# Two narrow-head cross-attentions with V as the stationary operand, and negated maxima carried in the contraction

### Which function is being tuned?

```python
# layer 0, cross-attention: 16 heads of 16 columns (row mask: scores of a masked batch become -50)
scores = clip(einsum('bhsd,bhtd->bhst', q, k) / 4, -50, 50)
scores = where(attend, scores, -10000); scores = clip(scores, -50, 50)
ctx = einsum('bhst,bhtd->bhsd', softmax(scores), v)
delta = layernorm(residual_scale * (ctx @ Wo.T + bo)) * ln_gamma + ln_beta
# layer 2, cross-attention: 32 query heads of 8 columns, 8 groups of keys and values
qh = (q @ Wq.T) -> 32 heads; kh = (k @ Wk.T) -> 8 groups; vh = (v @ Wv.T) -> 8 groups
kh, vh = repeat(kh, 4), repeat(vh, 4)
attn = softmax(einsum('bhqd,bhkd->bhqk', qh, kh) / sqrt(8))
out = einsum('bhqk,bhkd->bhqd', attn, vh) @ Wfc.T + bfc
# others: layer 0 quantised MLP, layer 1 attention with 16 heads of 128 and a 32-expert layer,
# layer 2 4-bit MLP, layer 3 decayed scan, a 16-expert layer
```

### Which lines change?

In `l2x` the products run in another form. Query and key weights are padded on GpSimd once. The keys of each group are put in a 128-row operand with zeros elsewhere, and with two rows of ones beside them (`kexp`, eight VectorE operations). A first set of eight score products serves only the maxima. These are transposed, added to the query operand as rows that meet the rows of ones, and a second set of eight products gives the transposed scores already lowered by their maxima. One exponential per eighth follows. V, with a column of ones for the sums, is the stationary operand against 512 columns of probabilities, writing to rows 32j of a bank. ScalarE copies that output and TensorE turns it back. In layer 0 the exponential comes first, out of PSUM, and the clip after it in SBUF at exp(-50) and exp(50). V is stationary there too, and the same copy and transposes follow. The PACE tables and the memory of the operands change with it.

```diff
 PE, layer 0:
-                    pe.wait_ge(st("l0x_exp", p), nth(i, 4, j))
-                    for h in range(4 * j, 4 * j + 4):
-                        ins = mm(b[0][:, h * 17:(h + 1) * 17], [(w.big1[:, h * P:(h + 1) * P], w.va[:, h, :])])
+                    pe.wait_ge(st("l0x_clip", p), nth(i, 4, j))
+                    for n in range(4):
+                        h, k = 4 * j + n, j * 512 + n * P
+                        ins = pe.matmul(b[0][32 * n:32 * n + 17, j * P:(j + 1) * P], w.va[:, h, 0:17],
+                                        w.big1[:, k:k + P], start=True, stop=True)
...
+                for j in range(4):
+                    ins = pe.transpose(b[1][:, j * P:(j + 1) * P], w.big2[:, 512 + j * P:512 + (j + 1) * P], ident[:])
 PE, l2x:
-                             [(wq2[:, c, m * P:(m + 1) * P], w.hT[:, c, :]) for c in range(DC)])
+                for r in range(4):
+                    ins = mm(b[1][:, r * P:(r + 1) * P], [(wqp2[:, c, r, :], w.hT[:, c, :]) for c in range(DC)])
...
-                    mm(b[u % 2][:], [(w.qT[:, u // 4, :], big[:, (u % 4) * 512:(u % 4 + 1) * 512])])\
-                        ins = pe.transpose(b[PT_BANK][:, r * P:(r + 1) * P], w.big2[:, k:k + P], ident[:])
-                        ins = mm(b[O_BANK][:, h * 8:(h + 1) * 8], [(w.big2[:, k:k + P], w.v[:, u * 8:(u + 1) * 8])])
+                for k in range(8):
...
+                    ins = pe.matmul(b[j][:], w.big2[:, r * P:(r + 1) * P],
+                                    kexp[p][:, half:half + 4, :], start=True, stop=True)
...
+                for r in range(4):
+                    ins = pe.transpose(b[0][:, r * P:(r + 1) * P], w.big2[:, 512 + r * P:512 + (r + 1) * P], ident[:])
...
+                def scores(f):
+                    g = 2 * (f % 4) + f // 4
...
+                    pe.matmul(b[EXP_BANK[f % 2]][:], kexp[p][:, g, :], w.big2[:, 0:512], start=True, stop=True)\
...
+                def values(f):
...
+                    ins = pe.matmul(b[2 + f // 4][32 * j:32 * j + 9, :], w.v[:, g * 32:g * 32 + 9],
+                                    (w.big0, w.big1)[f // 4][:, j * 512:(j + 1) * 512], start=True, stop=True)
...
+                def back(a):
...
+                        ins = pe.transpose(b[2 + a][:, r * P:(r + 1) * P], w.big2[:, k:k + P], ident[:])
 ACT, l2x:
-                    for r in range(4):
-                        k = (u % 2) * 512 + r * P
-                        ins = act.activation(w.big2[:, k:k + P], b[u % 2][:, r * P:(r + 1) * P], ACT.Exp,
-                                             bias=w.nm[:, u % 2, r:r + 1], accum_out=w.den[:, 4 * u + r:4 * u + r + 1])
+                    act.activation((w.big0, w.big1)[f // 4][:, (f % 4) * 512:(f % 4 + 1) * 512], b[EXP_BANK[f % 2]][:], ACT.Exp)\
+                        .then_inc(st("gqa_exp", p), 1)
 DVE, l2x:
-                expand_keys(dve, w, 0).then_inc(st("cross_wide0", p), 1)
-                dve.tensor_copy(w.big2[:, k:k + 512], b[PT_BANK][:]).then_inc(st("gqa_pTs", p), 1)
+                for g in range(8):
+                    ins = dve.tensor_scalar(kexp[p][:, g, :], b[3][:, 0:P], ksel[:, g:g + 1], ksel[:, 8 + g:9 + g], ALU.mult, ALU.add)
...
+                dve.tensor_tensor(w.big2[:, 0:512], w.big2[:, 0:512], b[0][:], ALU.add).then_inc(st("cross_wide1", p), 1)
 POOL, l2x:
-                expand_keys(pool, W[p], 1).then_inc(st("cross_wide1", p), 1)
```

More of the change, by code:

```diff
@@ L49 @@
+        front1=(3.69, 9.21, 26.72, 31.41, 36.82, 76.89, 81.31, 88.56, 90.36, 92.15, 93.28),
+        back0=(74, 78.57, 147.18),
+        back1=(48.08, 50.27, 106.97),
+        l2x0=(3.04,),
+        l2x1=(5.03,),
+        rest0=(3.25, 19.77, 24.39, 29.1),
+        rest1=(5.12, 32.17, 36.71, 41.36),
     ),
     pe=dict(
-        front0=(1.97, 8.54, 9.67, 14.97, 16.6, 17.84, 19.11, 20.07, 20.41, 21.03, 22.75, 24.36, 25.43, 49.28, 50.68,
-            70.47, 75.91, 76.93, 89.5, 90.57, 92.55, 94.46, 96.46),
@@ L53 @@
[L53 to L58, removed]
@@ new lines @@
+        front1=(0, 6.54, 7.55, 11.02, 12.07, 13.02, 14.01, 14.97, 15.3, 16.72, 17.05, 19.33, 21.2, 22.45, 48.11,
+            49.12, 69.14, 71.57, 73.03, 78.17, 80.88, 82.82, 84.73, 86.68),
+        back0=(1.5, 2.55, 7.36, 23.19, 23.72, 35.7, 36.24, 37.23, 44.27, 46.27, 46.81, 48.8, 50.74, 51.28, 53.27,
+            65.85, 69.29, 74.28, 81.7, 85.69, 87.66, 93.1, 98.51, 105.32, 107.29, 109.53, 111.94, 113.45,
+            122.46, 122.99, 125.46, 126, 126.99, 131.64, 133.64, 134.18, 136.17, 138.11, 138.65, 140.64, 141.65,
+            143.59, 148.53),
@@ new lines @@
+        back1=(0, 0.99, 4.31, 13.63, 14.17, 16.99, 17.53, 18.51, 24.84, 26.81, 27.35, 32.21, 34.14, 34.68, 39.34,
+            40.36, 42.3, 44.24, 52.29, 54.28, 56.23, 58.14, 60.05, 61.97, 63.91, 67.79, 68.78, 71.23, 80.17,
+            80.71, 83.18, 83.72, 84.7, 89.58, 91.55, 92.09, 95.02, 96.95, 97.49, 100.42, 101.44, 103.38, 109.26),
+        l2x0=(0, 5.46, 6.59, 9.57, 10.62, 11.58, 12.56, 13.52, 14.57, 15.58, 16.6, 19.56, 21.55, 22.54, 24.45,
+            25.44, 26.43, 26.48, 27.47, 27.52, 28.5, 28.56, 29.54, 30.56, 31.13, 32.12, 32.2, 33.18, 34.25,
+            36.25, 38.76, 40.05),
@@ L80 @@
[L80 to L83, removed]
+        front0=(4.15, 9.02, 16.87, 18.51, 19.48, 20.95, 23.95, 28.03, 51.79, 57.09, 59.91, 78.06, 93.97, 94.69,
+            98.39, 100.27, 102.27, 104.19),
+        front1=(1.64, 6.96, 12.22, 13.17, 14.16, 15.12, 17.84, 21.86, 48.53, 52.81, 55.63, 70.28, 79.23, 79.96,
+            85.63, 87.51, 89.31, 91.1),
@@ new lines @@
+        back0=(4.16, 5.71, 15.76, 17.32, 28.37, 32.06, 35.51, 39.19, 39.87, 41.22, 46.96, 47.97, 51.43, 52.44,
+            54.43, 82.48, 109.41, 110.7, 112.63, 116.66, 118.07, 121.08, 124.09, 127.13, 130.14, 130.81, 131.49,
+            134.5, 135.34, 138.8, 139.81, 141.8),
+        back1=(1.82, 3.38, 7.51, 9.07, 12.08, 15.09, 20.33, 23.34, 24.01, 24.69, 27.7, 31.38, 34.83, 38.52, 40.55,
+            53.12, 66, 68.93, 70.28, 74.43, 75.79, 78.79, 81.8, 84.84, 87.85, 88.53, 89.2, 92.24, 93.25, 97.64,
+            98.66, 101.59),
@@ new lines @@
+        back0=(4.63, 10.07, 13.48, 21.96, 31.53, 32.61, 38.37, 40.67, 44.38, 71.38, 77.12, 80.02, 87.81, 91.27,
+            95.17, 100.57, 109.41, 114.62, 116.26, 121.23, 124.24, 125.31, 128.13, 130.29, 134.65, 145.68,
+            147.98, 148.98),
+        back1=(3.08, 5.48, 7.79, 12.41, 15.76, 16.84, 19.65, 23.49, 27.85, 45.46, 48.84, 51.03, 56.38, 58.72,
+            61.07, 63.42, 66, 73.85, 75.48, 78.94, 81.95, 83.03, 85.84, 90.19, 93.64, 105.47, 107.74, 111.79),
+        l2x0=(0.9, 4.88, 5.31, 12.18, 12.98, 13.75, 14.52, 15.28, 16.05, 16.82, 17.76, 20.25, 31.28, 37.14, 41.21),
@@ L102 @@
+        l2x1=(2.89, 8.58, 8.95, 21.7, 24.6, 34.4, 35.41, 36.4, 37.92, 38.91, 40.2, 42.32, 51.94, 56.48, 59.49),
+        rest0=(1.2, 4.97, 5.37, 16.52, 20.56, 25.19, 32.02, 36.56),
+        rest1=(3.1, 7.44, 7.81, 28.95, 32.94, 37.48, 42.13, 43.07),
     ),
@@ L272, in build @@
         hid = [pairs[:, PARTS + k * 512:PARTS + (k + 1) * 512] for k in range(2, 4)]
-        wq2, wk2, wkx2, wv2, wo2 = take(DC, D), take(DC, 64), take(DC, D), take(DC, 64), take(DC, D)
+        wq2, wk2, wkp2, wv2, wo2 = take(DC, D), take(DC, 64), take(DC, P), take(DC, 64), take(DC, D)
+        wqp2 = take(DC, 4, P)
         bo2 = take(D)
+        kexp = [take(8, P) for _ in range(PAIR)]
         up_q, dn_q = take(DC, 1024, dt=I32), take(8, D, dt=I32)
@@ L642, in _ @@
             landed(pool, "l2x")
+            for n, t in enumerate((wqp2, wkp2)):
+                pool.memset(t, 0.0).then_inc(s("padded"), 1)
+                pool.wait_ge(s("padded"), n + 1)
             for c in range(DC):
-                pool.tensor_copy(wkx2[:, c, :].rearrange("p (g r d) -> p g r d", g=8, r=4),
-                                 wk2[:, c, :].rearrange("p (g d) -> p g d", g=8).unsqueeze(2).to_broadcast([P, 8, 4, 8]))\
-                    .then_inc(s("wkx2"), 1)
+                pool.tensor_copy(wkp2[:, c, :].rearrange("p (j n) -> p j n", j=4)[:, :, 0:16],
+                                 wk2[:, c, :].rearrange("p (j n) -> p j n", j=4)).then_inc(s("padded"), 1)
+                for r in range(4):
+                    ins = pool.tensor_copy(wqp2[:, c, r, :].rearrange("p (j g d) -> p j g d", j=4, g=4)[:, :, 0:2, :],
+                                           wq2[:, c, :].rearrange("p (j g r d) -> p j g r d", j=4, g=2, r=4)[:, :, :, r, :])
+                ins.then_inc(s("padded"), 1)
             def l2x(i, p):
@@ L956, in l2x @@
                 landed(pe, "l2x")
-                pe.wait_ge(s("wkx2"), 2)
+                pe.wait_ge(s("padded"), 6)
                 pe.wait_ge(st("ct", p), of_turn(i, 16, 16 * (TURNS + 1)))
-                for m in range(DC):
-                    ins = mm(b[3][:, m * P:(m + 1) * P],
-                             [(wkx2[:, c, m * P:(m + 1) * P], w.ct[:, c, :]) for c in range(DC)])
-                ins.then_inc(st("cross_k", p), 1)
```

(171 more changed lines are left out.)

99 lines of the change are left out of this document (36 added, 63 removed).

### Where does the old version spend its time?

One profiled execution on the slowest core, in us unless ns is written; L12 is line 12 of the kernel. 1 busy time (PEld: TensorE's weight loads), 2 busy tenths in 40 slices (PEclk: granted clock), 3 DMA queues, 4 the chain that ended last, 5 costly groups with the idle time before them and its releaser, 6 DMA issues.

```text
span 1776.9 us, 21720 instructions
## 1 busy us (share of the span) xinstructions
PE 1396.5 (79%) x7028; PEld 1068.9 (60%) x7032; DVE 1187.1 (67%) x2672; ACT 591.7 (33%) x1743; POOL 365.0 (21%) x276
## 2 busy tenths in 40 slices
PE   3378873888738887388878999998969687786998
PEld 2245652456524565245657888886756566575887
DVE  6775557756577565775647777778576665756776
ACT  1234432344323443234432222221515142431322
POOL 1020010200102001020034544532020110205441
PEclk9799986899868998689988999997889788887999
DMA  9200000000000000000035111110000000000110
GB/s 317 97 7 1 1 1 0 6 0 0 1 0 6 0 0 1 0 0 0 0 113 132 44 53 44 44 53 1 1 6 0 6 0 6 0 0 27 45 35 24
DMA packets 59358, 47.65 MB, mean 27 GB/s; under 512 B 6896, under 2 KB 56464, under 8 KB 58672
## 3 DMA queue, kind: packets, MB, share of 16 engines
q1 hardware_dynamic: 59312, 47.16, 8.9%
HBM read 46.09 MB, written 1.05 MB: 27 GB/s over the span
## 4 chain that ended last, share of the span: by engine, by line
PE 57%; DVE 20%; issue 17%; ACT 3%; POOL 1%; DMA 0%; DVEq 0%; SPq 0%; POOLq 0%
PE bank L673 47%; PE bank L842 5%; DVE pairs L1326 2%; PE bank L991 2%; PE bank L827 1%; ACT pairs L1057 1%; POOL pairs L615 1%; DVE pairs L1545 1%; DVE pairs L1332 1%; DVE pairs L1320 1%; DVE pairs L1319 1%; ACT pairs L1245 1%; PE bank L698 1%; DVE pairs L1482 1%; DVE pairs L1557 1%
## 5 line engine op out<-in xcount | busy, mean ns | idle before, releaser
L673 PE MATMUL bank<-parts 128*128 128x512 f32 (+1 forms) x2400 | 427.5, 341 | 19.3 <-DVE arena L1671 13.3
L673 PEld LDWEIGHTS bank<-parts 128*128 128x128 f32 x2400 | 375.5, 193 | 71.2 <-DVE arena L1671 14.2
L673 PE MATMUL bank<-pairs 128*128 128x128 f32 (+3 forms) x1600 | 333.2, 349 | 17.6 <-ACT pairs L1057 11.9
L1057 ACT ACTIVATE pairs<-bank 128x512 f32<-128x512 f32 (+4 forms) x264 | 137.5, 538 | 521.5 <-PE bank L673 171.9
L615 POOL TENSOR_TENSOR pairs<-pairs,neg_half 128x1 f32<-128x1 f32 x104 | 62.2, 598 | 1098.7 <-DVE pairs L1327 1098.7
L673 PEld LDWEIGHTS bank<-pairs 128*128 128x128 f32 x1600 | 225.6, 204 | 85.4 <-issue 68.6
L673 PE MATMUL bank<-arena,pairs 128*128 128x512 f32 (+3 forms) x636 | 229.3, 513 | 18.9 <-ACT pairs L1057 9.8
L673 PEld LDWEIGHTS bank<-arena,pairs 128*128 128x128 f32 (+1 forms) x640 | 115.8, 187 | 112.2 <-issue 76.8
L1703 DVE SCALAR_TENSOR_TENSOR x_sb<-bank,arena,x_sb 128x256 f32<-128x256 f32 x400 | 165.8, 476 | 21.0 <-PE bank L673 19.6
L842 PE MATMUL bank<-arena,pairs 128*128 128x256 f32 x512 | 119.9, 382 | 20.1 <-ACT pairs L1057 20.1
L583 POOL TENSOR_TENSOR parts<-arena,ones 128x768 fp32r<-128x768 f32 x50 | 93.5, 1869 | 199.5 <-PE bank L673 192.2
(11 more groups left out here) (157 smaller groups left out, 1736.6 us busy)
## 6 DMA issues: line engine op xcount, KB each, us to landing
arena<-L_ffn_weg SPq DMA_DIRECT2D x32, 128.0 KB, 2.1
arena<-L_ffn_weu SPq DMA_DIRECT2D x32, 128.0 KB, 2.3
arena<-L_ffn_wed SPq DMA_DIRECT2D x32, 128.0 KB, 2.3
arena<-L_ffn_W SPq DMA_DIRECT2D x2, 1024.0 KB, 6.0
arena<-ctx SPq DMA_DIRECT2D x16, 128.0 KB, 2.2
arena<-L_xattn_Wq SPq DMA_DIRECT2D x1, 2048.0 KB, 13.8
arena<-L_xattn_Wo SPq DMA_DIRECT2D x1, 2048.0 KB, 17.5
arena<-L_ffn_wq SPq DMA_DIRECT2D x1, 2048.0 KB, 11.0
```

The costliest lines, as they stand in the source:

```text
L673: ins = pe.matmul(o, l, r, start=(k == 0), stop=(k == len(pairs) - 1))
L1057: return act.activation(o, src, ACT.Copy, scale=scale)
```

### How long did it take before?

| what | us |
|---|---|
| median of 3 runs | 1778.82 |
| the profiled execution | 1778.84 |
| its span in the trace | 1776.9 |
| TensorE (PE) busy over the span | 1396.5 (79%) |
| VectorE (DVE) busy | 1187.1 (67%) |
| ScalarE (ACT) busy | 591.7 (33%) |
| GpSimd (POOL) busy | 365.0 (21%) |
| turn of the second loop, 1322 to 1418: PE, DVE, ACT busy | 75.42, 63.86, 33.69 |
| same turn, granted TensorE clock | 0.84 |

### What was expected?

TensorE was taken to bound the 32-head attention. A net +7 to +8 us in each of four turns, about +30, with 0 to +1 us per turn in the 16-head attention, gave 1805 us, range 1774 to 1830.

### Did it help?

The edit hardly moved the run time (+0.34%).

The changed kernel takes 1786.31 us (median of 11 runs, 1782.86 to 1790.56) against 1780.06 us (median of 11) for the kernel before. The ratio is 1.0034 with a 95% interval of 1.0023 to 1.0045, so it is slower by a third of a per cent.

The account below looks back on a forecast made before the run.

Parts of the forecast that it names:

- The 16-head attention "0 to +1 us per turn": 16-head attention: cheaper VectorE clip against an added ScalarE copy and four transposes in the chain, 0 to +1 us per turn.
- TensorE as the bound of the 32-head attention: 32-head attention before: TensorE sets the pace, 2.14 us per eighth, busy 26.06 of 28 us; ScalarE and VectorE have idle time.
- the three wide products per eighth: 32-head attention: scores for maxima, transposed scores and values, 512 columns and 0.86 us each; 20.6 us per sequence.
- eight eighths of 2.14 us: 32-head attention before the change: TensorE time per sequence, 17.1 us, set against 22.5 us for the new form.
- The widening of the keys that is saved: Start of the 32-head attention: without GpSimd's 5.29 and VectorE's 2.28 us, scores start near 1333; 5 to 7 us back per turn.
- the clock still at half there: 32-head attention: without the widening, scores could start near 1333, at a clock still half.
- The terms of a turn (11, 2 and 2 us less 5 to 7): 32-head turn: products 11 us more per pair, padded query projection 2, bubble 2, less saved widening; net +7 to +8.
- The rival, value products that cost next to nothing: 32-head attention: nine-column value products overlap transposed scores, 13.8 us off each turn, kernel near 1755 us; chance of faster 0.20.

### Why was the prediction wrong?

The main cause of the result: what the change does in the 32-head attention makes the kernel 24.5 us slower, what it does in the 16-head attention, with the new weaving order of the first loop, makes it 18 us faster, and the difference is what was measured, 6.25 us (1786.31 against 1780.06). With the 32-head change alone the kernel took 1804.0 us, with the 16-head change and its order alone 1761.6 us, beside 1779.5 for the kernel before. The forecast was 1805 us, 26 more than before: the loss has the sign that was forecast and a quarter of the size.

- **The 16-head attention "0 to +1 us per turn": wrong, and this is the step that failed.** It was -18 us over the four turns. The forecast had counted the added ScalarE copy (it took 0.60 us), the four transposes (0.66 us) and the cheaper clip, and took little of it because two sequences overlap there. It left out what V stationary does on TensorE. In the kernel before, TensorE worked there for 14.61 us without a break, and 17.42 of the 18.23 us of the stage, so its work set the pace. The narrow products with V stationary write to four different groups of 32 rows, and four of them take 0.41 us instead of 0.96. The cheaper clip, which the forecast had named, is worth nothing: with the exponential before the clip alone the kernel took 1778.75 us, against 1779.53. V stationary gave 8.6 us in the old weaving order and 15.5 us in the new one, and the new order 1.6 us without V stationary and 8.5 us with it.
- **TensorE as the bound of the 32-head attention, and the three wide products per eighth: right.** In the changed kernel it is busy 41.32 of 43 us there at full clock, while VectorE and ScalarE are busy 8.54 and 12.32 us. The 32-head part cost 24.5 us, forecast were about 30.
- **The size of its terms: partly luck, as two errors nearly cancel.** A value product and a score product in turn take 2.02 us and not 2 x 0.86 = 1.72. That is 2.4 us more per sequence, about 19 us in all four turns (an estimate from these two numbers), which was not in the sum. On the other side the old form was priced too low: eight eighths of 2.14 us make 34.2 us for a pair of sequences, but from its first maxima to the transposes that end the attention the kernel before took 40.2 us, with narrow products and waits at both ends. The changed kernel took 53.1 us for the same stretch, so a pair costs 12.9 us more; the terms of the forecast make 15. The Trainium skill states, in "TensorEngine Tiling (Array Packing)", section Key Properties, that changing the tiling mode drains the engine. The 0.15 us at each change between a full and a narrow product agrees with that. No run here shows the drain itself.
- **The widening of the keys that is saved: right.** The first maxima come 10.1 us after the turn's first transposes instead of 16.1, which is 6 us (forecast 5 to 7), and nothing holds up VectorE's operations of the norm any more. The forecast had the clock still at half there. It rose earlier: the changed kernel's eight score products took 7.11 us at full clock, where the kernel before made its first two in 3.75 us at half.
- **The sums: three are off by a few us.** The terms of a turn (11, 2 and 2 us less 5 to 7) make +8 to +10 and not +7 to +8; 1778.8 and 30 make 1809 and not 1805; and 13.8 us off each of four turns leads from 1805 to 1750 and not 1755. None of them changes the outcome.
- **The rival, value products that cost next to nothing: right as a mechanism, but not in the order in which the kernel issues them.** It was said that nine-column products in different column groups (the groups of 32 rows of a bank to which they write) overlap the score products. They do not: each has its own 1.0 us. But they do overlap each other. With the value products of four eighths issued behind each other, and nothing else changed, four take 1.05 us and the kernel 1743.75 us, 42.6 us less. So the alternation of narrow products with full ones costs more than the 24.5 us that the 32-head change loses. The Trainium skill, "TensorE: Matmul & The Clock Gate", section Why this matters for your kernels, says to put each small output at its own 32 partitions, so that each lands in a column group of its own. This trace agrees where the products are neighbours (1.05 us for four, against 1.0 us for one between full products). Where a full product stands between them it shows no overlap.

What stays open: why order and V stationary give more together than apart. From the first score product to the transposes of the second sequence's result, the 16-head attention of the second turn took 18.23 us before, 17.27 with V stationary alone, 19.28 with the new order alone and 14.53 with both, and only with both was the granted clock 1.00 throughout (0.87, 0.87 and 0.88 in the others). But in the third and fourth turns the changed kernel begins this stage at half clock again and takes 16.6 and 16.7 us, and over four turns the stage accounts for 8.4 of the 16.9 us that its first loop gains. With V stationary in the old order the expert activation begins 4.6 us earlier (923.1 against 927.7), but the kernel is 9 us faster than before. The rest lies in code that is the same, and was not traced to a cause.

### What carries over to other kernels?

In this kernel narrow products with the small operand stationary paid where neighbours in the program wrote to different groups of 32 rows, and did not where a full product stood between them. So try issuing four of them behind each other, not one after each full product. Before a stage is called neutral, count its TensorE time too: where the trace showed one unbroken TensorE stretch, cheaper VectorE work gave nothing (1778.75 against 1779.53 us), and shorter TensorE work gave 8.6 to 15.5 us.

### What did the runs show of the hardware that was not expected?

- Four float32 products of 512 columns with nine stationary columns each, in four column groups, took 1.05 us together, and one of them between full products 1.0 us.
- Each change between a full and a nine-column product cost about 0.15 us: (2.02 - 2 x 0.86) / 2.
- Beside GpSimd's widening of the keys, VectorE operations on 256 columns took 3.7 us. Without it the same lines take 0.35 and 0.43 us.
- In the second to fourth turns of the old order the query projection of the 16-head attention ran at half clock (2.07 us for eight instructions). In the new order it ran at full clock in the second turn (1.16 us) and at half in the third and fourth of the changed kernel; with the 16-head change alone, whose first loop is the same code, it was 1.93 and 1.51 us for the two sequences of the second turn, 1.16 in the third and 2.08 in the fourth. So the clock of a stage differed between turns and between executions of the same steps.
